# Who issues the later loads, and in which slot the input tiles, laplacian rows, weight halves and last mixes run

**Trace summary.** The page is one execution under the profiler, slowest core; times in us unless marked ns, Lnnn a source line. Parts: engine busy times, 40 slices in busy tenths (PEclk is TensorE's granted clock), DMA queues, the critical chain, the costliest instruction groups (busy, mean ns, idle before and its releaser), DMA issues.

```text
span 1754.1 us, 25760 instructions
## 1 busy us (share of the span) xinstructions
PE 1646.0 (94%) x7522; PEld 738.2 (42%) x7522; DVE 1323.9 (75%) x2017; ACT 939.2 (54%) x2079; POOL 859.3 (49%) x1088
## 2 busy tenths in 40 slices
PE   3869989899999999999999999999999999999997
PEld 1334434344444444444444444444444444444443
DVE  6897778687876868778775886978777697877433
ACT  4444445466555555665465565556555465665441
POOL 2444546465544645555453655646554474644112
PEclk9979989999999999999999999999999999999999
DMA  9155474877546576565656556675757457575422
GB/s 312 49 115 114 93 148 110 197 134 149 124 92 134 115 157 121 130 146 106 145 109 147 109 113 144 119 161 126 162 101 151 82 117 164 112 136 108 84 55 54
DMA packets 555267, 221.22 MB, mean 126 GB/s; under 512 B 503490, under 2 KB 520162, under 8 KB 552440
## 3 DMA queue, kind: packets, MB, share of 16 engines
q1 hardware_dynamic: 552576, 212.24, 57.5%
q10 hardware_dynamic: 2552, 7.34, 1.1%
HBM read 80.04 MB, written 16.78 MB: 55 GB/s over the span
## 4 chain that ended last, share of the span: by engine, by line
PE 44%; DVE 20%; issue 11%; POOL 9%; DMA 6%; ACT 5%; SPq 3%; DVEq 0%; POOLq 0%; ACTq 0%
PE phi L1161 17%; PE hp L1146 16%; PE fp L1235 5%; POOL tiny L599 4%; PE fp L1120 4%; DVE xr L887 4%; DVE late L887 3%; DVE tiny L922 3%; DVE y L887 3%; DMA ft<-hl 2%; PE fp L1217 2%; DMA x3t<-hl 2%; DVE hl L887 2%; POOL lh L599 2%; POOL xr L599 1%
## 5 line engine op out<-in xcount | busy, mean ns | idle before, releaser
L1161 PE MATMUL phi<-w2s,late 128*128 128x512 f16 x3072 | 708.8, 381 | 4.9 <-DVE w2s L887 4.9
L1146 PE MATMUL hp<-w1s,x3t 128*128 128x512 f16 x3072 | 704.8, 379 | 1.9 <-ACT hp L724 1.9
L599 POOL TENSOR_TENSOR tiny<-tiny 128x1 f32<-128x1 f32 x544 | 263.9, 485 | 667.7 <-DVE tiny L891 428.1
L1161 PEld LDWEIGHTS phi<-w2s,late 128*128 128x128 f16 x3072 | 301.5, 98 | 371.8 <-issue 12.8
L1146 PEld LDWEIGHTS hp<-w1s,x3t 128*128 128x128 f16 x3072 | 300.4, 98 | 365.1 <-issue 4.3
L732 ACT ACTIVATE hp<-hp 128x512 f32<-128x512 f32 x256 | 148.9, 582 | 271.0 <-PE hp L1146 270.7
L724 ACT ACTIVATE hl<-xr 128x512 f16<-128x512 f32 x120 | 75.4, 628 | 286.8 <-DVE xr L887 278.5
L887 DVE SCALAR_TENSOR_TENSOR xr<-y,tiny,xr 128x512 f32<-128x512 f32 x128 | 171.7, 1342 | 20.9 <-issue 18.8
L887 DVE SCALAR_TENSOR_TENSOR late<-hp,late 128x512 f16<-128x512 f32 x187 | 127.6, 682 | 67.7 <-ACT late L739 67.4
L887 DVE SCALAR_TENSOR_TENSOR hl<-xr,hl 128x512 f16<-128x512 f32 x120 | 87.0, 725 | 76.8 <-ACT hl L724 76.8
L1120 PE MATMUL fp<-ft,ws 128*128 128x512 f16 (+1 forms) x396 | 94.5, 396 | 47.9 <-DMA ft<-hl 29.1
(11 more groups left out here) (144 smaller groups left out, 1817.7 us busy)
## 6 DMA issues: line engine op xcount, KB each, us to landing
xin<-in_x SPq DMA_DIRECT2D x16, 1024.0 KB
out<-xr SPq DMA_DIRECT2D x48, 256.0 KB, 3.0
wraw<-in_L_cond_W SPq DMA_DIRECT2D x32, 256.0 KB, 3.1
xin<-in_x SPq DMA_DIRECT2D x32, 252.0 KB
wraw<-in_L_cond_down_w SPq DMA_DIRECT2D x16, 256.0 KB, 2.9
wraw<-in_L_cond_up_w SPq DMA_DIRECT2D x16, 256.0 KB, 3.4
vec<-in_L_cond_ln_g SPq DMA_DIRECT2D x16, 256.0 KB, 3.9
vec<-in_L_cond_ln_b SPq DMA_DIRECT2D x16, 256.0 KB, 5.2
```

What stands on the lines that cost most here:

```text
L599: pool.tensor_tensor(out_, a, b, op).then_inc(done, 1)
L1146: last = pe.matmul(h, x3t[:, u, k, j * P:(j + 1) * P], w1s[:, v, k, cols], start=False, stop=(k == NT - 1 and u == 1), skip_group_check=is ...
L1161: last = pe.matmul(phi[:, n % 2], ht[:, q % 4, u, k], w2s[:, v, NT * fc + k], start=(fc == 0 and k == 0 and t == 0), stop=(fc == FB - 1 an ...
```

**Old kernel.**

| | before |
|---|---|
| median of 3 runs | 1758.09 us |
| the profiled execution's own time | 1755.96 us |
| its span in the profile | 1754.1 us |
| PE (TensorE matmul) busy | 1646.0 us, 94% |
| DVE (VectorE) busy | 1323.9 us, 75% |
| ACT (ScalarE) busy | 939.2 us, 54% |
| POOL (GpSimd) busy | 859.3 us, 49% |
| mean granted TensorE clock | 0.983 |

**Task.**

```python
x = x + zX*lap_x(x) + zY*lap_y(x) + zR*x*(1 - x)         # laplacian rows, per batch
for ids in (id1, id2):                                   # two adapters, weights gathered by id
    z = relu(x @ Wd[id] + bd[id])                        # 512 -> 128
    x = x + LN(x + z @ Wu[id] + bu[id]) * g[id] + b[id]  # 128 -> 512
h   = LN(gelu(x @ W1 + b1)) * g1 + be1                   # first products, 512 -> 2048
phi = LN(h @ W2 + b2) * g2 + be2                         # second products, 2048 -> 512
for l in range(16):                                      # scan over the batches
    s = (1 - a) * s + a * phi[l]
    if (l + 1) % 4 == 0:                                 # mix with the state of two batches ago
        s = LN(gelu(concat([s, s_list[l - 2]]) @ Wt + bt)) * gt + bet
    s_list.append(s)
out = x + s_list
```

**Patch.** Four things move; no arithmetic does.

- The loaders (`load_x`, `load_raw`, `load_vec`, `load_up`) take the issuing engine as an argument. For the third batch on (m > 2 for `x` as `LX`, w >= 4 for the rest) ScalarE issues them at the slot they had, instead of SyncE.
- For m > 3 the last two input tiles are transposed in slots -1 and 0 of the batch's frame instead of 0 and 1, and for m >= 4 the laplacian rows come one slot sooner. The last two `T 2` of a batch go one slot later for m > 2.
- The weight halves (`CW`, w >= 2): ScalarE's high half goes first in its slot, ahead of the gelu of the hidden block; VectorE's low half moves from slot g + 1 to the end of slot g.
- The mixes of the last three tiles (61, 62, 63) run in slots 259, 260 and 261, behind the last second product (slot 258), each in a PSUM bank of its own. Before, they ran in slots 255, 259 and 263, in one bank.

The diff (blank lines, the removed copies of the loaders, which differ from the new ones only in `sp` for `eng`, and the calls for the first batch, now with `sp` as argument, are left out):

```diff
@@ -52,13 +52,21 @@
 SLOT = {g: [] for g in range(-9, NQ + TAIL)}
+LAST_MIX = NTILE - 3
+def mix_bank(n):
+    return 2 if n <= LAST_MIX else n - LAST_MIX - 1
 def is_mix(n):
     return n // NT % EVERY == EVERY - 1
-FIRST = {1: (2, 3, 4, 5), 2: (0, 1, 2, 3)}
+FIRST = {1: (2, 3, 4, 5), 2: (0, 1, 2, 3), 3: (-5, -3, 0, 1)}
 def place_bias(at, c, w):
@@ -71,7 +79,7 @@
 def place_front(m):
     b = 16 * (m - 1)
-    for j, c in enumerate(FIRST.get(m, (-5, -3, 0, 1))):
+    for j, c in enumerate(FIRST.get(m, (-5, -3, -1, 0))):
         SLOT[b + c].append(("T", 0, m, j))
     b += (0, 3, 1)[m] if m < 3 else 0
     at = lambda c, *events: SLOT[b + c].extend(events)
@@ -97,7 +105,7 @@
         at(11 + j, ("U", 1, m, j))
         if j + 1 < NT:
             at(11 + j, ("XG", 1, m, j + 1))
-        at(12 + 2 * j, ("T", 2, m, j))
+        at((12, 14, 16 + (m > 2), 18 + (m > 2))[j], ("T", 2, m, j))
     if m + 1 < L:
         at(10, ("LR", 2 * m + 2))
@@ -107,7 +115,7 @@
     at = lambda c, *events: SLOT[b + c].extend(events)
     if m > 1:
         at({2: 5, 3: 4}.get(m, 1), ("LX", m))
-    for r, c in enumerate({1: (16, 17, 18, 19), 2: (11, 13, 15, 17), 3: (8, 10, 12, 14)}.get(m, (5, 8, 11, 14))):
+    for r, c in enumerate({1: (16, 17, 18, 19), 2: (11, 13, 15, 17), 3: (8, 10, 12, 14)}.get(m, (4, 7, 10, 13))):
         at(c, ("LP", m, r))
         at(c + 1 + (m > 2), ("L0", m, r))
@@ -129,13 +137,26 @@
 def place_mix(n):
     l, j = divmod(n, NT)
     at = lambda c, *events: SLOT[NT * n + c].extend(events)
-    at(9, ("T", 4, l, j), ("XS", n))
-    at(11, ("MX", n))
-    c = int(n == NTILE - 2)
-    at(12 + c, ("MA", n))
-    at(13 + c, ("MN", n))
-    at(14 + c, ("MB", n))
-    at(15 + c, ("ST", n))
+    at(9, ("T", 4, l, j))
+    if n < LAST_MIX:
+        at(9, ("XS", n))
+        at(11, ("MX", n))
+        at(12, ("MA", n))
+        at(13, ("MN", n))
+        at(14, ("MB", n))
+        at(15, ("ST", n))
+    else:
+        k = n - LAST_MIX
+        SLOT[NQ + 3 + k].append(("MX", n))
+        if k < 2:
+            at(9, ("XS", n))
+        SLOT[NQ + (6, 7, 9)[k]].append(("MA", n))
+        SLOT[NQ + (6, 8, 10)[k]].append(("MN", n))
+        SLOT[NQ + (7, 9, 11)[k]].append(("MB", n))
+        SLOT[NQ + (8, 10, 12)[k]].append(("ST", n))
+        if k == 0:
+            SLOT[NQ + 8].append(("XS", NTILE - 1))
@@ -425,55 +446,55 @@
...
+        def load_x(eng, m):
+
+            wait(eng, l0x, m * NT)
+            src = x[m]
+            for dst, rws in ((xin[:, 1:NT + 1], rows_of(src)),
+                             (xin[1:P - 1, 0], src[3:D - 8:NT]), (xin[P - 1:P, 0], src[D - 5:D - 4]),
+                             (xin[0:1, 0], src[1:2]),
+                             (xin[0:P - 2, NT + 1], src[NT:D - 4:NT]), (xin[P - 2:P - 1, NT + 1], src[D - 4:D - 3]),
+                             (xin[P - 1:P, NT + 1], src[D - 2:D - 1])):
+                eng.dma_start(dst, rws).then_inc(xin_ld, 16)
+
+        def pick(eng, w):
+            return eng.value_load(ids[0:1, w % 2, w // 2:w // 2 + 1], min_val=0, max_val=n_ids[w % 2] - 1)
+
+        def load_raw(eng, w):
+
+            i = pick(eng, w)
+            wait(eng, wc_lo, w)
+            eng.dma_start(wraw[:, 0].rearrange("p (k b) -> p k b", k=NT),
+                         dn_w[w % 2][bass.ds(i, 1)].rearrange("a (k p) b -> p (a k) b", p=P)).then_inc(raw_ld, 16)
+            eng.dma_start(wraw[:, 1], up_w[w % 2][bass.ds(i, 1)].rearrange("a k d -> (a k) d")).then_inc(raw_ld, 16)
+
+        def load_vec(eng, w):
+
+            i = pick(eng, w)
+            wait(eng, xn_done, ups_before(w))
+            for n, t in enumerate((ln_g[w % 2], ln_b[w % 2])):
+                eng.dma_start(vec_of(w)[:, n], t[bass.ds(i, 1)].to_broadcast([P, D]))\
+                    .then_inc(vec1_ld if w == 1 else vec_ld, 16)
+
+        def load_up(eng, w):
+
+            i = pick(eng, w)
+            if w >= 2:
+                eng.wait_ge(relu_done, down_of(w % 2, w // 2 - 1, NT - 1))
+            wait(eng, ubl_done, min(w, 2 * SEEDED_UP))
+            if w < 2 * SEEDED_UP:
+                for n, t in enumerate((up_b[w % 2], ln_b[w % 2])):
+                    eng.dma_start(ubr[2 * n:2 * n + 2], t[bass.ds(i, 1)].to_broadcast([2, D])).then_inc(ubr_ld, 16)
+            else:
+                wait(eng, us_done, (w - 2 * SEEDED_UP) * NT)
+                eng.dma_start(ub[:, :], up_b[w % 2][bass.ds(i, 1)].to_broadcast([P, D])).then_inc(ubr_ld, 16)
+            eng.dma_start(dnb[:, w % 2:w % 2 + 1], dn_b[w % 2][bass.ds(i, 1)].rearrange("a p -> p a"))\
+                .then_inc(dnb_ld[w % 2], 16)
+
...
@@ -511,20 +532,20 @@
             def event(e):
                 if e[0] == "T":
                     turn(*e[1:])
-                if e[0] == "LV":
-                    load_vec(e[1])
-                if e[0] == "LU":
-                    load_up(e[1])
+                if e[0] == "LV" and e[1] < 2 * SEEDED_UP:
+                    load_vec(sp, e[1])
+                if e[0] == "LU" and e[1] < 2 * SEEDED_UP:
+                    load_up(sp, e[1])
                 if e[0] == "RW":
                     for n, t in enumerate((b2, g2, be2, gt)):
                         sp.dma_start(rows[:, n], spread(t).to_broadcast([P, D])).then_inc(s_rows, 16)
                 if e[0] == "W1L":
                     sp.wait_ge(s_w1l, 1)
                     sp.dma_start(w1_raw[e[1]], w1[e[1] * P:(e[1] + 1) * P, :]).then_inc(s_w1ld[e[1]], 16)
-                if e[0] == "LR":
-                    load_raw(e[1])
-                if e[0] == "LX":
-                    load_x(e[1])
+                if e[0] == "LR" and e[1] < 2 * SEEDED_UP:
+                    load_raw(sp, e[1])
+                if e[0] == "LX" and e[1] <= SEEDED_UP:
+                    load_x(sp, e[1])
                 if e[0] == "BL":
                     k = e[1]
                     if k == 0:
@@ -754,6 +775,15 @@
             def event(e):
                 if e[0] == "W2L":
                     load_w2(e[1])
+                if e[0] == "LV" and e[1] >= 2 * SEEDED_UP:
+                    load_vec(act, e[1])
+                if e[0] == "LU" and e[1] >= 2 * SEEDED_UP:
+                    load_up(act, e[1])
+                if e[0] == "LR" and e[1] >= 2 * SEEDED_UP:
+                    act.wait_ge(s_ids, 32)
+                    load_raw(act, e[1])
+                if e[0] == "LX" and e[1] > SEEDED_UP:
+                    load_x(act, e[1])
                 if e[0] == "X":
                     t, j = e[1:]
                     act.wait_ge(tr_done, CROSS[t, j] + 1)
@@ -817,9 +847,10 @@
                         act.wait_ge(up_done, ups_of(w - 1))
                     copy(zs[:, 0, cols], z, zhi_done)
                 if e[0] == "MA":
-                    k = nth_mix(e[1])
+                    n = e[1]
+                    k = nth_mix(n)
                     act.wait_ge(mx_done, k + 1)
-                    act.activation(fp[:, 2], fp[:, 2], ACT.Gelu, scale=1.0 / WS).then_inc(mg_done, 1)
+                    act.activation(fp[:, mix_bank(n)], fp[:, mix_bank(n)], ACT.Gelu, scale=1.0 / WS).then_inc(mg_done, 1)
                 if e[0] == "UA":
                     w = e[1]
                     act.wait_ge(ubr_ld, ubr_loads(w))
@@ -873,13 +904,17 @@
             act.activation(coef[:, :, 4], cin[:, 3], ACT.Sigmoid).then_inc(s_sig, 1)
             for g in sorted(SLOT):
                 for e in SLOT[g]:
+                    if e[0] == "CW" and e[1] >= 2:
+                        event(e)
+                for e in SLOT[g]:
                     early(e)
                 if 0 <= g < NQ:
                     hidden(g)
                 if 0 <= g + 2 < NQ and is_seeded(g + 2):
                     seed(g + 2)
                 for e in SLOT[g]:
-                    event(e)
+                    if e[0] != "CW" or e[1] < 2:
+                        event(e)
         @block.vector
         def _(dve):
@@ -1013,7 +1048,7 @@
                     dve.wait_ge(rh_done, n * 2 + 2)
                     dve.wait_ge(w2_done, FB * (n + 1))
                     wait(dve, s_done, n)
-                    if n >= 2 and is_mix(n - 2):
+                    if 2 <= n < NTILE - 1 and is_mix(n - 2):
                         dve.wait_ge(ms_done, nth_mix(n - 2) + 1)
                     stt(y4, phi[:, n % 2], rh, crow, ALU.mult, ALU.add, y2_done)
                     dve.wait_ge(y2_done, n + 1)
@@ -1033,12 +1068,12 @@
                     n = e[1]
                     k = nth_mix(n)
                     dve.wait_ge(mg_done, k + 1)
-                    dve.bn_stats(bng, fp[:, 2]).then_inc(gbn_done, 1)
+                    dve.bn_stats(bng, fp[:, mix_bank(n)]).then_inc(gbn_done, 1)
                     wait(dve, grs_done, k * 2)
                     aggr(mvg, bng, gbn_done, k + 1, gmv_done)
                     dve.wait_ge(gmv_done, k + 1)
-                    dve.wait_ge(s_done, min(n + 2, NTILE))
-                    stt(y4, fp[:, 2], mvg[:, 0:1], gtr, ALU.subtract, ALU.mult, gy_done)
```

(29 more changed lines are left out.)

**Forecast.** TensorE was taken to bound the kernel, idling mostly ahead of the adapters' down products. 1758.1 - 24 (those waits) - 2.5 (tail) + 2 (ScalarE's new work) = about 1734 us, 8 times in 10 between 1722 and 1750.

**After the run.** Run time stayed within half a per cent, up by 0.34%.

| | before | after |
|---|---|---|
| median | 1757.68 us (4 runs, 1757.02 to 1759.38) | 1764.3 us (4 runs, 1762.16 to 1767.65) |
| ratio, 95% interval | | 1.0034 (1.0018 to 1.0049) |
| profiled execution's time | 1755.96 us | 1767.65 us |
| its span | 1754.1 us | 1765.7 us |
| PE busy | 1646.0 us | 1648.8 us |

The kernel is 6.6 us slower by the medians; the profiled execution is the slowest of its four and stands 11.6 us of span above the one of before. The loads that moved are those of x from the fourth batch on (13 of 16 batches) and the weights, vectors and biases from the third on (14 of 16).

The account below looks back on a forecast made before the run.

Parts of the forecast that it names:

- The loads on ScalarE free SyncE's queue, so the transposes gain: Input tiles ahead of down products: a slot earlier, loads on ScalarE, transposes gain at least two products against waits to 5.4 us.
- ScalarE's new work costs 2 us: At slot 3, raw-weight load issued between the down product's relu and the first up product's seed: 2 us allowed as loss.
- Two thirds of the 36.4 us ahead of the down products go, 24 us of gain: TensorE's waits at line 1120, 20.2 us for input tiles and 16.2 us for low weight halves: about 24 us go.
- some of their lateness only moves: Down-product waits: the rest of the 36.4 us, beyond two thirds, stays because VectorE and ScalarE are in order.
- The late mixes close the gap in the tail, 2.5 us: Tail, between the last two mixes: TensorE stands 2.9 us, 0.4 of it bias matmul; the gap closes, 2.5 us gained.
- The way to the other side: ScalarE's load issues delay seeds and gelus, 26 groups wait 1.5 us more: 1764 us; chance of over 0.2% slower 0.07.

**Why the prediction was wrong.**

**The main cause.** The change is slower because ScalarE issues the loads of x from the fourth batch on and of weights, vectors and biases from the third on: with those loads put back on SyncE, and all else as changed, the kernel took 1743.9 us, against 1764.3 us with them and 1757.7 us before. Two things make these 20.4 us. The first is the order of transfers: loads issued beside a transpose of SyncE's queue made it land later. The second is ScalarE's own time: it stands 139 us around the issues and makes the seeds of the up products late. When the loads stayed on SyncE and ScalarE only read the ids, made the same waits and spent some of the time in small copies, the kernel took 1751.1 us, 4 to 7 us more than with the loads on SyncE, by intervals that overlap; the real cost is likely above that, as these copies and gaps were 106 us where the real ones are 139. In the old slots and order the two are clear of the noise: such copies cost 31 us and the loads themselves about 109. TensorE's waits between 250 and 1700 us grow from 35.6 us with the loads on SyncE to 39.8 with those copies and to 54.9 with the loads on ScalarE. Of the 19.3 us, 9.1 are waits for transposed input tiles, which the copies did not bring back at all (5.4 us, against 5.5 and 14.6), and 10.9 are waits for up seeds, of which the copies brought 6.3; the other waits together change little. So both causes are at work and neither is small; the exact split is not shown, since the copies were lighter than the issues.

**Where the sum missed.** The forecast was 24.5 us faster and the kernel was 6.6 us slower, 31 us apart. About 18 of them lie in the loads (20.4 us instead of 2), about 13 in the waits ahead of the down products (a net gain of 10 to 11 us instead of 24).

**The loads on ScalarE free SyncE's queue, so the transposes gain: this step failed.** SyncE's queue was read as a queue of issue time only, 2.69 us for x. It was also an order. In it the 1 MB x load starts after the transpose that TensorE needs next; from ScalarE it can start beside it. With the loads on ScalarE in the old slots the last input tile's transpose was issued at 657.26 us, the x load at 657.32 us, and the down product could start 11.4 us after the issue where it had been 5.8 us. Small loads do the same on a smaller scale: with only the weight, vector and bias loads on ScalarE a down product started 5.28 us after its tile's transpose was issued, where one queue gave 4.23. The Trainium skill says in "DMA: Bandwidth & Descriptors", section "Issuing engines are not separate DMA queues", that DMAs run on the same 16 DMA engines whoever issues them and interleave, and that a second issuer saves only issue time. The traces agree: what was issued beside the transposes made them land later, by 5.5 us and by at least 1.05 us in the two places read.

**ScalarE's new work costs 2 us: this term was mis-sized.** The prediction allowed 2 us for the raw-weight load that ScalarE issues between the relu of a down product and the seed of the next up product. The path is real, and it is seen in the trace after (ScalarE with its queue, then TensorE):

```profile
438.88 0.60 ACT L745 ACTIVATE zs<-fp 128x512 f16<-128x512 f32 x1
440.51 0.42 ACTq L467 DMA_DIRECT2D wraw<-in_L_cond_W  x1
441.03 0.76 ACTq L469 DMA_DIRECT2D wraw<-in_L_cond_W  x1
441.89 0.60 ACT L745 ACTIVATE fp<-ub 128x512 f32<-128x512 f32 x1 [2.41 <-issue]
```

```profile
442.64 1.35 PE L1255 MATMUL fp<-ws,zs 128*128 128x512 f16 x3 [2.25 <-ACT fp L745]
443.78 3.94 PE L1199 MATMUL phi<-w2s,late 128*128 128x512 f16 x12
```

The seed is 2.41 us late with nothing but the issue before it, TensorE waits 2.25 us, and the products behind run slower (3.94 us for twelve matmuls, not 2.75; the granted clock was 1.00 before the wait and 0.50 from 444 to 446 us). From 250 to 1700 us ScalarE has 13 such gaps ahead of up seeds, 21.4 us in all. Put against all loads on SyncE, the up-seed waits are 28.4 us and not 17.5, and the copies in place of the issues, lighter than they are, cost 4 to 7 us by themselves where 2 us were allowed for the loads. The vector and bias loads had no term in the sum, and of ScalarE's 139 us around its issues, with the waits that the loads make, 81 are theirs and 33 those of the raw weights.

**Two thirds of the 36.4 us ahead of the down products go, 24 us of gain: this step failed too. The waits went, most of the time did not.** With the loads on SyncE 30.9 of the 36.4 us went, more than was forecast. But 14.6 us more were spent waiting for the up products' seeds (17.5 instead of 2.9), 4.4 more for the first products' seeds and 3.9 for the low half of `zs`, the left operand of the up product. TensorE's waits from 250 to 1700 us went from 41.7 to 35.6 us, 6.1 us net, and its busy time from 1646.0 to 1641.8 us. With the 2.7 us of the tail that is 13.0 us, about the 12.7 us that this kernel gained, half of the 26.5 us that the sum had. The prediction said that "some of their lateness only moves", and left a third of the waits for that; it was most of them: of 30.9 us, 24.8 came back as other waits. The earlier slots have much to do with it: with the input tiles and laplacian rows back in their old slots and the loads on ScalarE the up-seed waits were 7.1 us instead of 28.4, though TensorE then waited 61.3 us for tiles, which gives ScalarE time. With the weight halves' order taken back instead they were 20.1 us. Neither was tried with the loads on SyncE. How it moves is seen in one batch of the kernel after: ScalarE copies the first adapter's normalised tile ahead of the gelu and the seed, so it waits for VectorE.

```profile
1495.90 0.63 ACT L745 ACTIVATE hl<-xr 128x512 f16<-128x512 f32 x1 [5.80 <-DVE xr L922]
...
1498.75 0.60 ACT L745 ACTIVATE fp<-ub 128x512 f32<-128x512 f32 x1
```

```profile
1499.50 0.81 PE L1255 MATMUL fp<-ws,zs 128*128 128x512 f16 x3 [0.80 <-ACT fp L745]
```

Before that, GpSimd's laplacian adds, a slot sooner now, meet VectorE's work on the states (VectorE, then GpSimd):

```profile
1488.06 1.83 DVE L922 SCALAR_TENSOR_TENSOR late<-late,coef,rows 128x512 f32<-128x512 f32 x1
1489.81 1.41 DVE L922 SCALAR_TENSOR_TENSOR tiny<-tiny 128x1 f32<-128x1 f32 x2
```

```profile
1488.07 1.27 POOL L620 TENSOR_TENSOR la<-la,xin 128x512 f32<-128x512 f32 x1
1489.30 1.71 POOL L620 TENSOR_TENSOR xr<-x,vec 128x512 f32<-128x512 f32 x1
```

At the same place of the kernel before, with GpSimd idle, these two took 0.74 and 0.35 us. The Trainium skill states in "SBUF — State Buffer", section "🔬 SBUF: two separate sides", that a VectorE instruction with two inputs in SBUF and a GpSimd instruction that reads SBUF take a shared port pair in turns, for the whole instruction. The 1.83 us beside 0.74 agree with that; that this is what makes the seeds late is a reading of this batch and not shown.

**The late mixes close the gap in the tail, 2.5 us: right.** From the last first product to the end of the last mix are 26.56 us and were 29.29 us, 2.7 us less.

**The way to the other side.** The prediction's rival had 1764 us: load issues on ScalarE delay each of 26 down and up groups by 1.5 us, 39 us, while 33 us is won. The time is what was measured, and that is luck. The loads cost 20.4 us and not 39, the rest of the change won 12.7 us and not 33 (a figure that no term gives; the sum's own gains are 26.5 us), and part of the cost was late transposes, which this rival did not have.

**What the parts of the change do to each other.** With the loads on ScalarE, taking the earlier tiles and laplacian rows back cost 45 us more (1809.4 us), taking the weight halves' order back 35 us more (1798.9 us), and both 102 us more (1866.3 us). All of the front a slot forward mostly repairs what the loads break; with the loads on SyncE the whole of it, late mixes included, is worth 12.7 us.

**What to carry to other kernels.**

A queue is an order as well as a cost: before a load is moved to another engine's queue, look at which transposes it has so far stood behind and at what moment the new issuer will start it, since a load started beside a needed transpose can make it land later, as here (11.4 us after the issue instead of 5.8). A wait that ends in front of one product is worth only what the next in-order engine has left; sum all the waits of the bounding engine in the window before and after, and not the one that was attacked. And where a change has parts that shift work earlier and a part that adds load, time them apart: here one part cost 20.4 us and hid a gain of 12.7.

**What the runs showed that was not expected.**

- The same move of loads cost 20.4 us with a slot of slack at the input tiles and weight halves, and 111 us without it.
- A stall of TensorE is paid again behind it: with the loads on ScalarE in the old slots and order, after a wait of 6.92 us twelve matmuls took 4.24 us instead of 2.75 at a granted clock of 0.50 in place of 1.00, and PE busy over the span was 1677.6 us where the kernel before had 1646.0, for the same 7522 instructions. After a wait of only 2.25 us in the kernel with the whole change they took 3.94 us. The mean granted clock was 0.959 in the first of these kernels, 0.984 in the second and 0.983 before the change.
- The two groups of loads (x, and the weights with vectors and biases) cost, moved one at a time, 13 and 16 us, and both together 20.4. That a transpose or a seed that is already late loses less to the second cause would explain it; no run shows it.
